# One-hot tiles of a histogram on one Trainium2 core, laid out with the lanes side by side instead of the eight columns

## The chip, the cores and the metric

The kernel runs on one core of one Trainium2 chip. Its time is the device time of one launch in microseconds (us). Before the change it was 2878.41 us, the median of three runs (2878.17 to 2881.36).

## The reference

Two layers are computed on `x` (10000 x 128, f32). The first is a graph layer over a dense 10000 x 10000 matrix:

```python
h = item_feat @ W_item.T + b_item
x = x + relu(adj @ h + (layernorm(x) @ W_user.T + b_user))
```

The second takes the rows of the result and a list of 524288 edges (`src`, `dst`, drawn from 0 to 32767), runs a small graph attention on 16 values a node, and picks two of four experts for every row:

```python
e = leaky_relu(a_src[src] + a_dst[dst])          # per head
alpha = exp(e - segment_max(e, dst)) / segment_sum(...)
agg = segment_sum(h[src] * alpha, dst)
scores = layernorm(agg).mean(heads)              # top 2 of 4 experts
out = sum over experts of gate * (gelu(y @ W1 + b1) @ W2 + b2)
```

Only 10000 of the 32768 node numbers exist as rows of `x`, so a source number of 9999 or more reads the last row ("clamped"). All clamped edges of one destination carry the same message; it is enough to count them. That count, one number for each of the 10000 destinations, is what the changed lines produce.

## The kernel before

The rows are cut into 20 batches of 512. Stage one (to about 1830 us of the span) is `adj @ h`: for each batch, 18 chunks of `adj` columns (`CHUNKS`, four or five blocks of 128 columns each) come in by DMA into `raw` from the queues of SP and ACT, VectorE turns each by 32 x 32 blocks (`turned`, L986), and TensorE multiplies the turned chunk by `h_items` in f32 (L764, two matmul records for one 128-column block). Three buffers of `raw` and two of `turned` couple the three. Around these stand the layer norms of the batch (L919 to L940 on VectorE, short transposes and a projection on TensorE).

Into the same loop VectorE and TensorE do the edges. In batches 0 to 12 VectorE sorts out the edges in `prep_steps`, a step or two behind each chunk, and a clamped edge gets a lane (destination modulo 128, `lane_bf`) and a block number (destination divided by 128, plus 128 so that it matches a constant, `blk_bf`). GpSimd meanwhile writes the other edges into lists by 480 indirect DMAs (L679).

In batches 13 to 19 (`HIST_FROM = 13`) the clamped edges are counted. They stand in 1472 columns of 128; `HG = 8` columns make one group, so there are 184 groups, 26 in each of the batches 13 to 18 and 28 in batch 19. For one group

- VectorE (`onehots`, L945 to L956) first waits until TensorE has used the buffer (`s_hist`), then compares the eight lanes of each partition with the numbers 0 to 127 (L952, 1024 results, bf16) and the eight block numbers with 0 to 79 (L954, 640 results);
- TensorE (`histogram`, L721 to L728) waits for that pair (`s_hot`) and does eight matmuls, one for each column: the 128 x 128 one-hot of the lanes is the stationary operand, the 128 x 80 one-hot of the blocks the moving one, and all sum into `hist_ps`.

Both one-hots are double buffered (`idx % 2`). On both engines the order is written out by hand: behind chunk `c` come the one or two groups that fall to it, then chunk `c + 1`. So a long pair on VectorE holds up the turning of the next chunk, and a long set of eight matmuls holds up the next chunk's product.

In memory `hot_lane` is `[partition, buffer, lane, column]`: the eight columns lie side by side, and the 128 lanes of one column stand 8 elements (16 bytes) apart. `hot_blk` is laid out likewise. VectorE runs through both in the order of memory; TensorE reads both with a step of 16 bytes. L277 and L278 clear column 0 of one buffer once, for the matmul that opens the sum (L804).

After stage one comes the attention (about 1850 to 2540 us), where TensorE's granted clock is 0.50, and then the experts, up to the end. The attention uses the counts; nothing else of it depends on these lines.

Of the kernel before, what the change touches and what calls it, by code (L numbers as in the profile page):

```python
# [8 lines left out]
BF16 = mybir.dt.bfloat16  # L9
# [3 lines left out]
P = 128  # L13
# [63 lines left out]
def adj_ffn_kernel(nc, x, adj, item_feat, W_item, b_item, W_user, b_user, W_gat, att_src, att_dst, b_gat,  # L77
# [39 lines left out]
    NBLK = NB * BATCH // P  # L117
    TPB = 6
    CAP = TPB * P
    HG = 8  # L120
# [17 lines left out]
    with ExitStack() as ctx:  # L138
# [28 lines left out]
        def psb(name, shape, dt=F32):  # L167
            return prep.enter_context(nc.sbuf_tensor(name, shape, dt))
# [11 lines left out]
        iota_col = psb("iota_col", [P, VH])  # L180
        iota_tail = psb("iota_tail", [P, NBLK, HG], BF16)
        tri = psb("tri", [P, P])
        hot_lane = psb("hot_lane", [P, 2, P, HG], BF16)
        hot_blk = psb("hot_blk", [P, 2, NBLK, HG], BF16)
        lane_bf = psb("lane_bf", [P, VC], BF16)
        blk_bf = psb("blk_bf", [P, VC], BF16)
        nval = psb("nval", [P, 5])
# [3 lines left out]
        hist_ps = prep.enter_context(nc.psum_tensor("hist_ps", [P, NBLK], F32))  # L191
# [18 lines left out]
        def prep_steps(dve, v):  # L210
# [5 lines left out]
            def step(ins, width=0):  # L216
                n[0] += 1
                ins.then_inc(s_prep, 1)
                yield 0.1 + width / 960.0
                dve.wait_ge(s_prep, n[0])  # L220
# [41 lines left out]
            for h in range(2):  # L262
# [11 lines left out]
            yield from step(v.tensor_scalar(work, dst_i, LO_BITS, None, ALU.logical_shift_right), VC / 2)  # L274
            yield from step(v.scalar_tensor_tensor(out=blk_bf[:, :], in0=clamped, scalar=float(P), in1=work,
                                                   op0=ALU.mult, op1=ALU.add), VC)
            yield from step(v.memset(hot_lane[:, 0, :, 0], 0.0))  # L277
            yield from step(v.memset(hot_blk[:, 0, :, 0], 0.0))  # L278
            v.nop().then_inc(s_z, 1)


# [72 lines left out]
        def run_prep(steps, budget):  # L354
# [7 lines left out]
            return True  # L362

        prep_chain = prep_steps(nc.vector, nc.vector)


# [184 lines left out]
        with one:  # L551
# [168 lines left out]
            def _(pe):  # L720
                def histogram(g0, n, c):  # L721

                    for idx in range(c * n // NCH, (c + 1) * n // NCH):
                        pe.wait_ge(s_hot, g0 + idx + 1)
                        for j in range(HG):
                            mm = nc.tensor.matmul(hist_ps[:, :], hot_lane[:, idx % 2, :, j], hot_blk[:, idx % 2, :, j],  # L726
                                                  start=False, stop=False, skip_group_check=True)
                        mm.then_inc(s_hist, 1)  # L728

# [22 lines left out]
                def body(i, par, hist=None):  # L752
# [7 lines left out]
                    for c, nb in enumerate(CHUNKS):  # L760
                        pe.wait_ge(s_turn, i * NCH + c + 1)
                        t = turned[:, c % NT, 0:GR * 32 * nb].rearrange("p (g b r) -> p g b r", g=GR, b=nb)
                        for b in range(nb):
                            mm = nc.tensor.matmul(acc[par][:, 0:cols], h_items[:, COFF[c] + b, :], t[:, 0:cols // 32, b, :],  # L764
                                                  start=False, stop=False, skip_group_check=True)
                        mm.then_inc(s_mm, 1)
                        if hist is not None:
                            histogram(*hist, c)
                        if c == 2 and not first:
                            turn_r(i)  # L770
                        if c == 5:
                            pe.wait_ge(s_u, i + 1)
                            wait(pe, s_utc, i)
                            for k in range(4):
                                mm = nc.tensor.transpose(u_ps[:, k, :], u[:, k, :], ident[:, :])
                            mm.then_inc(s_ut, 1)
                        if c == 10 and not first:
                            turn_y(i)
                        if c == 12 and not first:
                            project(i)  # L780
# [18 lines left out]
                with pe.Fori(0, (HIST_FROM - 1 - BASE_AFTER) // 2) as k:  # L799
# [1 line left out]
                    body(k * 2 + BASE_AFTER + 2, 0)  # L801

                pe.wait_ge(s_z, 1)
                nc.tensor.matmul(hist_ps[:, :], hot_lane[:, 0, :, 0], hot_blk[:, 0, :, 0], start=True, stop=False,  # L804
                                 skip_group_check=True).then_inc(s_hist, 2)
                with pe.Fori(0, (NB - 1 - HIST_FROM) // 2) as k:
                    body(k * 2 + HIST_FROM, 1, (k * (2 * HIST_N), HIST_N))
# [100 lines left out]
            def _(dve):  # L908
                v = nc.vector
# [35 lines left out]
                def onehots(g0, n, c):  # L945

                    for idx in range(c * n // NCH, (c + 1) * n // NCH):

                        dve.wait_ge(s_hist, g0 + idx + 1 if not isinstance(g0 + idx, int) or g0 + idx else 2)
                        at_g = (g0 + idx) * HG  # L950
                        key = slice(at_g, at_g + HG) if isinstance(at_g, int) else bass.ds(at_g, HG)
                        v.tensor_tensor(hot_lane[:, idx % 2, :, :], lane_bf[:, key].unsqueeze(1).broadcast_to([P, P, HG]),  # L952
                                        iota_lane[:, :, :], ALU.is_equal)
                        v.tensor_tensor(hot_blk[:, idx % 2, :, :],  # L954
                                        blk_bf[:, key].unsqueeze(1).broadcast_to([P, NBLK, HG]),
                                        iota_tail[:, :, :], ALU.is_equal).then_inc(s_hot, 1)  # L956

# [7 lines left out]
                def body(i, par, hist=None):  # L965
# [11 lines left out]
                    for c, nb in enumerate(CHUNKS):  # L977
                        n = (LAST_COLS if last else BATCH) * nb
                        wait(dve, s_mm, i * NCH + c - NT + 1)
                        ld, piece = divmod(c, PER)  # L980
                        if piece == 0:
                            extra = 64 * (ld // NRAW + 1) if last else 0
                            dve.wait_ge(s_raw[ld % NRAW], (i * (NLD // NRAW) + ld // NRAW + 1) * 64 + extra)
                        groups = n // (32 * nb)
                        span = raw[:, ld % NRAW, 0:GR * 32 * LOADS[ld]].rearrange("p (g w) -> p g w", g=GR)
                        v.transpose(turned[:, c % NT, 0:n].rearrange("p (g w) -> p g w", g=groups),  # L986
                                    span[:, 0:groups, piece * nb * 32:(piece + 1) * nb * 32]).then_inc(s_turn, 1)
                        if hist is not None:
                            onehots(*hist, c)
                        else:  # L990
                            prepare(i)
                        if c == 1:
                            dve.wait_ge(s_x[par], half(i, par) * 16 + 16 + (16 if last else 0))
                            spread(xt[:, par, :, :], 0)
                        if c == 3:
                            invert(0, 1 if first else i * 2)
                        if c == 6 and not first:
                            x1_stats(i, 1 - par)
                        if c == 9 and not first:
                            invert(1, i * 2 + 1)  # L1000
# [1054 lines left out]
```

## Time and profile before

| | before |
|---|---|
| median of the runs | 2878.41 us |
| profiled execution, its own time | 2877.14 us |
| span in the trace | 2874.2 us |
| VectorE busy | 2218.2 us (77%) |
| TensorE matmul busy | 2426.2 us (84%) |
| the six batches 13 to 18 | 1118.84 to 1747.86 us of the span |

The span is the time from the first to the last instruction on the core; the profiled execution is 2.9 us longer. A busy TensorE is not one at its peak, since its matmuls are pipelined and their ends are modelled: where the pace of matmuls matters it is taken from the starts of consecutive ones. The last part of the chain that ended last is the experts; what stage one takes moves everything behind it.

### The profile page before, as it was taken

Reading aid. Unit: us, or ns where it says so; the run is one execution under the profiler, and the core shown is the slowest. Engines: PE = TensorE matmul, PEld = TensorE weight load, DVE = VectorE, ACT = ScalarE, POOL = GpSimd, SP = SyncE. Lnnn points to the kernel's source line nnn. Section 1 sums busy time; section 2 is a strip of 40 time slices with the busy share of each in tenths; the row PEclk is TensorE's granted clock in tenths of the full one; section 3 lists DMA queues with packets and bytes.
Section 4 is the critical chain, followed back from the end, with each engine's and each line's share of the span. In section 5 each row is a group of like instructions: output and inputs, shape, how many; then the busy total and the mean of one; then the engine's idle time right before and its main releaser. Section 6 shows DMA issues by size and latency. Waiting matters only on the chain. (4 is left out here: it accounts for less than half of the span.)

```text
span 2874.2 us, 36696 instructions
## 1 busy us (share of the span) xinstructions
PE 2426.2 (84%) x9539; PEld 1287.4 (45%) x9539; DVE 2218.2 (77%) x4018; ACT 452.4 (16%) x714; POOL 1044.7 (36%) x1027
## 2 busy tenths in 40 slices
PE   4699899999989999999999999455666556669999
PEld 3233334444434344655655667422233223346666
DVE  7799999998989997776776777467788778873333
ACT  3000000000000000000000000023333223333332
POOL 4100000000000005777777774277777777500000
PEclk9799999999999999999999999755555555579999
DMA  5899999999999999888888887411111111111111
GB/s 122 214 255 275 261 256 269 275 290 271 292 250 273 266 279 258 207 202 207 211 206 196 217 201 159 99 25 39 32 32 32 32 42 32 7 45 46 53 44 46
DMA packets 872031, 468.26 MB, mean 163 GB/s; under 512 B 83233, under 2 KB 863601, under 8 KB 871362
## 3 DMA queue, kind: packets, MB, share of 16 engines
q1 hardware_dynamic: 434146, 241.47, 34.3%
q10 hardware_dynamic: 406432, 216.32, 29.1%
q0 software_dynamic: 31296, 8.92, 3.3%
q14 instruction: 125, 1.02, 0.1%
q8 instruction: 32, 0.52, 0.1%
HBM read 449.33 MB, written 17.20 MB: 162 GB/s over the span
## 5 line engine op out<-in xcount | busy, mean ns | idle before, releaser
L764 PE MATMUL acc<-turned,h_items 128*128 128x512 f32 (+1 forms) x3120 | 1389.3, 595 | 76.6 <-DVE turned L986 75.7
L764 PEld LDWEIGHTS acc<-turned,h_items 128*128 128x128 f32 x3120 | 581.8, 193 | 771.6 <-issue 584.5
L986 DVE STREAM_TRANSPOSE turned<-raw 128x2048 f32<-128x2048 f32 (+3 forms) x360 | 876.7, 2435 | 53.5 <-DMA raw<-in_adj_dram 37.7
L679 POOL DMA_INDIRECT edge_lists<-pay,slot x480 | 495.1, 1031 | 1038.5 <-DVEq L346 873.0
L1184 POOL DMA_INDIRECT gath<-node_table,source_now x480 | 490.2, 1021 | 157.5 <-issue 140.1
L1434 DVE CUSTOM_DVE_ANT_0 junk<-as_rows,maskT 128x384 bf16<-128x384 f32 x640 | 312.8, 553 | 22.8 <-PE as_rows L1224 21.1
L1224 PE MATMUL as_rows<-asT,part_sel 12*128 12x384 bf16 x640 | 259.9, 506 | 13.2 <-DVE mx L1434 13.2
L1202 PE MATMUL turned_ps<-identb,as_cut 128*12 128x128 bf16 x480 | 61.1, 308 | 231.0 <-DVE as_cut L1339 208.9
L952 DVE TENSOR_TENSOR hot_lane<-lane_bf,iota_lane 128x1024 bf16<-128x1024 bf16 x184 | 123.9, 674 | 168.2 <-PE hist_ps L726 167.8
L1698 DVE SCALAR_TENSOR_TENSOR x1u<-experts,gate_now,x1u 128x128 f32<-128x128 f32 x316 | 110.6, 351 | 182.4 <-PE experts L1589 174.0
L726 PEld LDWEIGHTS hist_ps<-hot_blk,hot_lane 128*128 128x128 bf16 x1472 | 212.2, 146 | 64.4 <-issue 55.6
L726 PE MATMUL hist_ps<-hot_blk,hot_lane 128*128 128x80 bf16 x1472 | 240.4, 328 | 0.0
L1589 PE MATMUL experts<-w_sb,hidden 128*128 128x128 f32 x1264 | 163.8, 283 | 0.0
L1575 PE MATMUL hid<-yTu,w_sb 128*128 128x512 f32 (+1 forms) x320 | 149.1, 591 | 10.6 <-DMA yTu<-normed_columns 10.6
L1589 PEld LDWEIGHTS experts<-w_sb,hidden 128*128 128x128 f32 x1264 | 148.7, 193 | 18.1 <-issue 18.1
L1202 PEld LDWEIGHTS turned_ps<-identb,as_cut 128*12 128x12 bf16 x480 | 44.3, 124 | 245.2 <-issue 123.4
L1224 PEld LDWEIGHTS as_rows<-asT,part_sel 12*128 12x128 bf16 x640 | 65.1, 112 | 192.7 <-DVE mx L1434 158.1
L1625 ACT ACTIVATE hidden<-hid,b_sb 128x512 f32<-128x512 f32 (+1 forms) x160 | 105.7, 677 | 187.6 <-PE hid L1575 183.5
L820 ACT ACTIVATE rT<-acc,bias_user 128x512 f32<-128x512 f32 x20 | 13.7, 687 | 519.3 <-issue 446.6
L1314 ACT ACTIVATE hot<-turned_ps 128x1024 bf16<-128x1024 bf16 x60 | 61.4, 1024 | 186.6 <-PE turned_ps L1214 186.6
L954 DVE TENSOR_TENSOR hot_blk<-blk_bf,iota_tail 128x640 bf16<-128x640 bf16 x184 | 89.1, 484 | 0.0
L1575 PEld LDWEIGHTS hid<-yTu,w_sb 128*128 128x128 f32 x320 | 55.9, 194 | 50.7 <-issue 39.3
(259 smaller groups left out, 1662.0 us busy)
## 6 DMA issues: line engine op xcount, KB each, us to landing
raw<-in_adj_dram SPq DMA_DIRECT2D x456, 256.0 KB
raw<-in_adj_dram ACTq DMA_DIRECT2D x456, 256.0 KB
raw<-in_adj_dram ACTq DMA_DIRECT2D x228, 320.0 KB
raw<-in_adj_dram SPq DMA_DIRECT2D x228, 320.0 KB
lane_bc<-edge_lanes SPq DMA_DIRECT2D x20, 768.0 KB, 4.1
edge_lists<-pay,slot POOLq DMA_INDIRECT x480
gath<-node_table,source_now POOLq DMA_INDIRECT x480
x_rows<-x ACTq DMA_DIRECT2D x20, 256.0 KB
```

The lines of the kernel that those rows point to most:

```text
L679: nc.gpsimd.indirect_dma_start(lists, bass.IndirectOffsetOnAxis(ap=slot[:, j:j + 1], axis=0), pay[:, j:j + 1], None, bounds_check=NBLK * C ...
L726: mm = nc.tensor.matmul(hist_ps[:, :], hot_lane[:, idx % 2, :, j], hot_blk[:, idx % 2, :, j], start=False, stop=False, skip_group_check=True)
L764: mm = nc.tensor.matmul(acc[par][:, 0:cols], h_items[:, COFF[c] + b, :], t[:, 0:cols // 32, b, :], start=False, stop=False, skip_group_che ...
L952: v.tensor_tensor(hot_lane[:, idx % 2, :, :], lane_bf[:, key].unsqueeze(1).broadcast_to([P, P, HG]), iota_lane[:, :, :], ALU.is_equal)
L986: v.transpose(turned[:, c % NT, 0:n].rearrange("p (g w) -> p g w", g=groups), span[:, 0:groups, piece * nb * 32:(piece + 1) * nb * 32]).th ...
L1184: nc.gpsimd.indirect_dma_start(gath[:, par, t, :], None, table, bass.IndirectOffsetOnAxis(ap=source_now[:, par, t:t + 1], axis=0), bounds_ ...
L1224: nc.tensor.matmul(as_ps[h][:, :], part_sel[:, h, :], asT[:, tri * TRI * P:(tri + 1) * TRI * P], start=True, stop=True).then_inc(s_as, 1)
L1434: v.tensor_tensor_reduce(out=junk[:, h, :], in0=as_ps[h][:, :], in1=maskT[:, tri * TRI:(tri + 1) * TRI, :].rearrange("q t p -> q (t p)"), ...
L1575: nc.tensor.matmul(hid_ps[f % NHID][:, 0:cols], w1_sb[:, e, k * P:(k + 1) * P], yTu[:, par, 0:cols], start=True, stop=True).then_inc(s_hid, 1)
L1589: mm = nc.tensor.matmul(out_ps[b % NOUT][:, e, :], hidden[:, par, e * HALVES + k, b * P:(b + 1) * P], w2_sb[:, e, k, :], start=False, stop ...
L1625: nc.scalar.activation(hidden[:, par, f, 0:cols], hid_ps[f % NHID][:, 0:cols], ACT.Gelu, bias=b1_sb[:, e, k:k + 1]).then_inc(s_gelu, 1)
L1698: ins = v.scalar_tensor_tensor(out=x1u[:, par, b, :], in0=out_ps[b % NOUT][:, e, :], scalar=gate_now[:, par, b, e:e + 1], in1=x1u[:, par, ...
```

## The change

The two one-hot tiles are declared with the last two axes exchanged, `[partition, buffer, column, lane]`. For TensorE the 128 lanes, and the 80 blocks, of one column are now adjacent. VectorE goes through the results in the order in which it did (lane by lane, eight columns inside), with the same two inputs, and so writes each result 128 elements (256 bytes) behind the one before for `hot_lane`, 80 elements (160 bytes) for `hot_blk`, eight times, and then starts again one element further on. Waits, numbers of instructions, buffers and sizes stay as they are.

```diff
-        hot_lane = psb("hot_lane", [P, 2, P, HG], BF16)
-        hot_blk = psb("hot_blk", [P, 2, NBLK, HG], BF16)
+        hot_lane = psb("hot_lane", [P, 2, HG, P], BF16)
+        hot_blk = psb("hot_blk", [P, 2, HG, NBLK], BF16)
...
-            yield from step(v.memset(hot_lane[:, 0, :, 0], 0.0))
-            yield from step(v.memset(hot_blk[:, 0, :, 0], 0.0))
+            yield from step(v.memset(hot_lane[:, 0, 0, :], 0.0))
+            yield from step(v.memset(hot_blk[:, 0, 0, :], 0.0))
...
-                            mm = nc.tensor.matmul(hist_ps[:, :], hot_lane[:, idx % 2, :, j], hot_blk[:, idx % 2, :, j],
+                            mm = nc.tensor.matmul(hist_ps[:, :], hot_lane[:, idx % 2, j, :], hot_blk[:, idx % 2, j, :],
...
-                nc.tensor.matmul(hist_ps[:, :], hot_lane[:, 0, :, 0], hot_blk[:, 0, :, 0], start=True, stop=False,
+                nc.tensor.matmul(hist_ps[:, :], hot_lane[:, 0, 0, :], hot_blk[:, 0, 0, :], start=True, stop=False,
...
-                        v.tensor_tensor(hot_lane[:, idx % 2, :, :], lane_bf[:, key].unsqueeze(1).broadcast_to([P, P, HG]),
+                        v.tensor_tensor(hot_lane[:, idx % 2, :, :].rearrange("p j l -> p l j"), lane_bf[:, key].unsqueeze(1).broadcast_to([P, P, HG]),
                                         iota_lane[:, :, :], ALU.is_equal)
-                        v.tensor_tensor(hot_blk[:, idx % 2, :, :],
+                        v.tensor_tensor(hot_blk[:, idx % 2, :, :].rearrange("p j b -> p b j"),
                                         blk_bf[:, key].unsqueeze(1).broadcast_to([P, NBLK, HG]),
                                         iota_tail[:, :, :], ALU.is_equal).then_inc(s_hot, 1)
```

No instruction changes its place on any engine. On VectorE, in the loop over batches 13 to 18 behind chunk 3, where `onehots` is followed by `invert`, the order of before (-) and of the change (+) reads:

```order
 L949 REGISTER_ALU
 L952 ISA
-L952 TENSOR_TENSOR hot_lane<-lane_bf,iota_lane 128x1024
-L954 REGISTER_ALU
-L954 TENSOR_TENSOR hot_blk<-blk_bf,iota_tail 128x640
+L952 TENSOR_TENSOR hot_lane<-lane_bf,iota_lane 128x128x8
+L954 REGISTER_ALU
+L954 TENSOR_TENSOR hot_blk<-blk_bf,iota_tail 128x80x8
 L931 REGISTER_ALU
 L932 RECIPROCAL rdev<-dev 128x4
```

Only the shape of the output differs: one run of 1024 (or 640) elements has become 128 (or 80) rows of eight, and the instructions in front and behind are the same.

## Rows read from the trace of the kernel before

**Rows 1.** The page's head: span, then busy us, share and instructions of each engine.
```profile
span 2874.2 us, 36696 instructions
PE 2426.2 (84%) x9539; PEld 1287.4 (45%) x9539; DVE 2218.2 (77%) x4018; ACT 452.4 (16%) x714; POOL 1044.7 (36%) x1027
```

**Rows 2.** Busy time by stretch: batch 12, then 13, 14, 15 with 16, 17, 18, 19.
```profile
core 0: us, PE busy (x) PEld busy (x) DVE busy (x) ACT busy (x) POOL busy (x), PEclk, DMA share, GB/s
1046.32:1118.84 72.52, 69.81 (x175) 30.66 (x174) 65.26 (x71) 5.84 (x14) 15.48 (x16) 1.00 1.13 277
1118.84:1228.65 109.81, 105.15 (x380) 61.67 (x379) 75.12 (x96) 5.84 (x14) 84.37 (x84) 0.97 0.89 216
1228.65:1336.12 107.47, 107.47 (x412) 65.26 (x410) 75.26 (x96) 5.84 (x14) 78.27 (x77) 1.00 0.86 208
1336.12:1544.52 208.40, 206.51 (x777) 124.31 (x776) 150.34 (x188) 11.67 (x28) 158.62 (x153) 0.99 0.85 206
1645.51:1747.86 102.35, 102.35 (x390) 61.85 (x389) 75.21 (x96) 5.83 (x14) 75.20 (x73) 1.00 0.82 196
1747.86:1828.00 80.14, 80.14 (x428) 67.55 (x427) 59.09 (x99) 5.85 (x14) 12.95 (x11) 1.00 0.58 125
```

**Rows 3.** VectorE's waits in batches 13 to 18: total us, times, longest.
```profile
DVE hot_lane L952 <- PE hist_ps L726: 151.7, 87, 3.0
DVE turned_rest L975 <- issue: 9.8, 2, 5.0
DVE turned L986 <- DMA raw<-in_adj_dram: 7.7, 1, 7.7
```

**Rows 4.** Groups of the page: count | busy us, mean ns | idle before, releaser.
```profile
L952 DVE TENSOR_TENSOR hot_lane<-lane_bf,iota_lane 128x1024 bf16<-128x1024 bf16 x184 | 123.9, 674 | 168.2 <-PE hist_ps L726 167.8
L954 DVE TENSOR_TENSOR hot_blk<-blk_bf,iota_tail 128x640 bf16<-128x640 bf16 x184 | 89.1, 484 | 0.0
L726 PEld LDWEIGHTS hist_ps<-hot_blk,hot_lane 128*128 128x128 bf16 x1472 | 212.2, 146 | 64.4 <-issue 55.6
L726 PE MATMUL hist_ps<-hot_blk,hot_lane 128*128 128x80 bf16 x1472 | 240.4, 328 | 0.0
```

**Rows 5.** TensorE by time at the end of batch 14: start, length, line, count.
```profile
1329.72 3.61 PE L764 MATMUL acc<-turned,h_items 128*128 128x512 f32 x8
1333.17 2.55 PE L726 MATMUL hist_ps<-hot_blk,hot_lane 128*128 128x80 bf16 x16
1335.54 1.04 PE L782 MATMUL acc<-uT,w_userT 128*128 128x512 f32 x2
```

**Rows 6.** Attention stage: busy by stretch (clock 0.50), a matmul set in it, its mean.
```profile
1900.00:2000.00 100.00, 61.12 (x384) 29.42 (x384) 78.26 (x307) 31.38 (x35) 76.09 (x77) 0.50 0.17 34
1964.45 1.41 PE L1248 MATMUL agg<-pay_cut,hot 128*128 128x60 bf16 x24
L1248 PE MATMUL agg<-pay_cut,hot 128*128 128x60 bf16 x480 | 28.1, 236 | 5.6 <-DVE pay_cut L1339 5.6
```

**Rows 7.** VectorE groups by shape, with columns as in rows 4.
```profile
L49 DVE TENSOR_REDUCE score<-tmp 128x320 f32<-128x1280 f32 x1 | 2.4, 2420 | 0.0
L29 DVE TENSOR_REDUCE col<-tmp 128x80 f32<-128x1280 f32 x1 | 1.5, 1486 | 0.0
L31 DVE TENSOR_TENSOR tmp<-tmp,col 128x1280 f32<-128x1280 f32 x1 | 1.5, 1493 | 0.0
L332 DVE TENSOR_TENSOR bufB<-bufB,bufA 128x480 f32<-128x480 f32 x1 | 0.7, 659 | 0.0
L308 DVE MEMSET bufB<- 128x480 f32 x1 | 0.5, 458 | 0.2 <-DVE bufB L307 0.2
L241 DVE TENSOR_TENSOR_SCAN bufB<-bufA 128x2048 f32<-128x2048 f32 x2 | 8.8, 4403 | 0.0
```

**Rows 8.** The clearing of one column, by line: shortest, middle, longest ns.
```profile
L277 DVE MEMSET hot_lane<- x1: 165/165/165, 492.8 to 492.8; 128x128 bf16 x1
L278 DVE MEMSET hot_blk<- x1: 125/125/125, 493.3 to 493.3; 128x80 bf16 x1
```

**Rows 9.** Busy time by short stretch around a batch boundary, columns of rows 2.
```profile
1337.00:1340.00 3.00, 1.39 (x3) 0.46 (x4) 3.00 (x2) 0.00 (x0) 2.36 (x3) 1.00 0.03 3
1340.00:1344.00 4.00, 4.00 (x7) 1.57 (x6) 4.00 (x5) 0.00 (x0) 3.39 (x3) 0.57 0.80 223
```

## The prediction

> **What bounds the kernel now.** The head of the page comes first [rows 1]: TensorE is the busiest engine and VectorE is next, but the changed lines work only in batches 13 to 19, so the shares of the whole span say little. I therefore read the busy time batch by batch [rows 2]. Batch 12, without one-hots, takes 72.5 us; batches 13 to 18 run from 1118.84 to 1747.86, which is 629.0 us for six, or 104.8 us each. In them TensorE is busy for nearly the whole stretch at a granted clock of 0.97 to 1.00, while VectorE is busy for 75.2 us of each. Next come VectorE's waits in the same stretch [rows 3]: it waits 151.7 us, 25 us a batch, for TensorE to give a one-hot buffer back. All else that stops it is 9.8 + 7.7 us, 2.9 us a batch. So TensorE is the bound here, and VectorE has a reserve of some 27 us a batch, a good 1 us for each of the 26 groups.
>
> Last the pace of TensorE [rows 5]. Eight f32 matmuls of a chunk take from 1329.72 to 1333.17, 0.431 us each; the 16 histogram matmuls behind them take 2.37 us, 0.148 us each. With 156 of the first and 208 of the second, a batch has 67.3 + 30.8 us of them, and some 5 us of others, near the 103 us that TensorE is busy. The histogram is thus worth up to 31 us a batch on the engine that sets the pace.
>
> **TensorE's part: what the change takes away.** 128 weights and 80 moving columns are now adjacent. The nearest row with adjacent bf16 operands is the attention's L1248, 128 weights and 60 columns at a granted clock of 0.50 [rows 6]: 24 matmuls in 1.41 us, of which 0.236 us is the last one's own length, so (1.41 - 0.236) / 23 = 0.051 us a matmul. For 80 columns that is 0.068 us at this clock and 0.034 us at the full one. The other end is the present 0.148 us, if the step of 16 bytes was not what made it long. I take 0.034: the row has the same kind of operands and runs faster at half the clock. That is 208 x 0.114 = 23.7 us a batch off TensorE, leaving it some 79 us. The two bounds on the saving are 0 and 23.7 us.
>
> **VectorE's part: what the change adds.** The 184 pairs take 674 + 484 = 1158 ns each now [rows 4]; from the two sizes the slope is 190 / 384 = 0.495 ns an element, so two elements leave in the time that one takes in an f32 addition: L31 and L332 give (1493 - 659) / 800 = 1.04 ns an element and 159 ns beside it [rows 7]. With a stepped output pairs can no longer be written as one word, so I expect at least that single rate. What a step costs beyond it no row shows for a write of this size, and I bound it.
>
> - Below: the clearing of a column writes bf16 with a step of 16 bytes, 128 elements in 165 ns and 80 in 125 [rows 8], 0.83 ns an element; the adjacent clearing L308 has the same slope, (458 - 165) / 352 = 0.83 [rows 7]. So this step cost nothing, and the floor is 159 + 1.04 n: 1224 + 825 = 2049 ns a pair, 0.89 us more than now. (Below the present cost there is no row at all; that the two-at-a-time rate survives is kept as a rival.)
> - Middle: L49 reads with a step of 16 bytes and takes 2420 ns where L29 with as many adjacent elements takes 1486 [rows 7]. That is (2420 - 159) / 1280 = 1.77 ns an element, giving 1971 + 1292 = 3263 ns a pair, 2.10 us more.
> - Above: the slowest rate of any one pass in these rows is the scan L241, (4403 - 159) / 2048 = 2.07 ns [rows 7]: 2279 + 1484 = 3763 ns, 2.61 us more.
>
> I take the middle. The clearing moves only 128 elements with a short step, 16 times shorter than the new one; L49 streams 1280 elements and is the row that is nearest in length.
>
> The Trainium skill speaks to both halves. "VectorE: DVE Perf Modes", section "What auto-detection actually checks", has the engine take two 16-bit elements a cycle only when every operand has a step of one; the 0.495 ns of [rows 4] agree for the adjacent case, and by that rule alone the sum would be that of the first rival. "Vector Engine (DVE) Microarchitecture Reference", section "5.2 Measured stream behaviour on trn2", adds a rule against this change: a destination that jumps with every element pays for it, 1.71 ns an element at 4 KiB and 2.5 ns at 24 words of 4 bytes. Rows 8 disagree at 16 bytes, and no run here shows 160 or 256 bytes; with 2.5 ns the sum would be an estimated 3311 us.
>
> **The sum.** VectorE in a batch of 26 pairs: 75.2 + 26 x 2.10 + 2.9 = 132.7 us, against some 79 for TensorE. The engine that sets the pace has changed, and the wait of 25 us is gone from VectorE; what is late next is TensorE, which waits for the pair and for the turned chunk queued behind it on VectorE. From 104.8 to 132.7 is 27.9 us, six times: 167 us. Batch 19 has 28 pairs with smaller chunks: VectorE is busy 59.1 us of its 80.1 us [rows 2]. Of the 21.0 idle, 167.8 - 151.7 = 16.1 are the wait for TensorE [rows 3, 4], so some 5 us stay: 59.1 + 58.8 + 5 = 123 us, 43 us more. Together 210 us.
>
> TensorE's clock adds a little. Around a batch boundary matmuls filled only 1.39 of 3.00 us, and in the next 4 us the granted clock was 0.57, so for most of them its lower level of 1.2 GHz [rows 9]. With VectorE needing 132.7 / 18 = 7.4 us a chunk, TensorE would pause in every chunk and its clock should fall. At the lower level its 79 us become 158, more than VectorE's 132.7; but then it hardly pauses, and back-to-back work stood at 1.00 [rows 2]. So it alternates, and I add 3 us a batch, 18 us, between ends of 0 and (158 - 132.7) x 6 = 152.
>
> The small edits cost nothing visible: the two clearings take 0.3 us once [rows 8], and no wait, DMA or queue is touched. GpSimd's scatters run beside it all the while and end with batch 18; attention and experts follow unchanged. So the span's execution of 2877.1 us (1.3 below the median of the runs) becomes 2877 + 210 + 18 = 3105 us.
>
> **Rivals.**
> 1. *The step costs nothing beyond the single rate* (faster). A pair costs 0.89 us more, VectorE comes to 75.2 + 23.1 + 2.9 = 101.2 us, under the present 104.8: -3.6 x 6 = -22 us; batch 19 becomes 59.1 + 24.9 + 5 = 89, +9 us. That is 2864 us, as long as TensorE's matmuls do get shorter; if they keep 0.148 us, both engines need about 100 us, and with two buffers between them I estimate 0 to +3 us a batch, up to 2905. For it: rows 8 and the reserve of 1 us a pair [rows 3]. Against: L49.
> 2. *A step costs a second element's time* (slower still). At the scan's 2.07 ns: 75.2 + 67.9 + 2.9 = 146 us, +41 x 6, and batch 19 at 137, +57: 303 us, 3180 us. It decides from about 2 ns an element. For it: nothing here writes with so wide a step; against: it is the rate of a scan, which carries a sum.
> 3. *The two-at-a-time rate survives* and TensorE's saving is all gained: the bound is VectorE's 75.2 + 2.9 = 78.1, -26.7 x 6 = -160, batch 19 59.1 + 5 = 64, -16: 2701 us. Against it: the order in which the results are written puts no two of them side by side.
>
> **How the numbers follow.** Forecast 0.45, rival 1 0.30, rival 2 0.22, rival 3 0.03. The forecast's own range is 3070 to 3150 (the clock's term, and 1.7 to 1.9 ns an element). To hold 8 in 10 it must reach down to rival 1 and up to most of rival 2: 2858 to 3190. 0.2% is about what a measurement of this kernel can tell from no change. Rival 1 splits into 0.16 faster, 0.06 within 0.2% and 0.08 slower, by how much of TensorE's saving is real; with rival 3 that makes 0.19 faster, 0.06 the same and 0.45 + 0.22 + 0.08 = 0.75 slower.
>
> **What would show it.** In the changed kernel's groups L952 should take some 1970 ns and L954 some 1290 (1224 and 825 by rival 1, 2280 and 1480 by rival 2). Sixteen histogram matmuls should take 0.6 to 1.1 us, by the clock, in place of 2.37. VectorE's wait for `hist_ps` should be gone and its busy time in batches 13 to 18 near 130 us each; TensorE should now wait for `hot_blk` and `turned`, at a clock below 1. If VectorE's pair costs below 2.1 us, or TensorE's sets stay at 2.4 us, the forecast is wrong in that step.

## The result and the profile after

The changed kernel takes 3822.68 us (median of four runs, 3817.55 to 3823.89) against 2878.29 us on the same chip: 1.328 times as long, 95% interval 1.325 to 1.330. The direction of the forecast was right, its size was not: 3105 us were forecast, with 3190 us as the upper end of the range.

The head of the page after the change answers to [rows 1]:

```profile
span 3819.9 us, 36696 instructions
PE 2561.8 (67%) x9539; PEld 1236.9 (32%) x9539; DVE 3347.3 (88%) x4018; ACT 452.6 (12%) x714; POOL 1654.9 (43%) x1027
```

The span is 945.7 us longer. VectorE has 1129 us more of busy time, and GpSimd 610 us more, though the change gives GpSimd nothing to do. The groups of the page, answering to [rows 4], name the instructions (count, then busy us and mean ns, then idle time before them and its releaser):

```profile
L952 DVE TENSOR_TENSOR hot_lane<-lane_bf,iota_lane 128x1024 bf16<-128x1024 bf16 x184 | 871.7, 4737 | 0.0
L954 DVE TENSOR_TENSOR hot_blk<-blk_bf,iota_tail 128x640 bf16<-128x640 bf16 x184 | 561.2, 3050 | 0.0
L726 PE MATMUL hist_ps<-hot_blk,hot_lane 128*128 128x80 bf16 x1472 | 105.3, 231 | 620.1 <-DVE hot_blk L954 620.1
```

A pair costs 7.8 us by these means, where 1.16 us stood before and 3.26 us was forecast. TensorE's histogram matmuls, which waited for nothing in [rows 4], now wait 620.1 us for the one-hots. Busy time by stretch, with the columns of [rows 2], for batch 13, batches 14 to 18, and batch 19 with what follows:

```profile
1119.13:1361.12 241.99, 127.45 (x392) 55.18 (x390) 234.69 (x96) 5.84 (x14) 212.74 (x97) 0.74 0.40 102
1361.12:2538.20 1177.08, 607.75 (x1940) 266.77 (x1940) 1173.68 (x472) 29.17 (x70) 878.41 (x371) 0.73 0.36 90
2538.20:2770.00 231.80, 100.65 (x413) 66.42 (x414) 230.57 (x99) 5.84 (x14) 0.00 (x0) 0.61 0.16 41
```

Batches 13 to 18 last 1419.1 us, 236.5 us each, against 104.8 before: 790 us more. VectorE is busy for 1173.68 of 1177.08 us in five of them. Batch 19, up to the first instruction of the attention on VectorE, takes 237.4 us against 84.8 (1747.86 to 1832.65 before), 152.6 us more. The two together are 943 of the 945.7 us.

The waits of the same stretch, 1119 to 2770 us, show that nothing else holds VectorE up. These are all of its waits for other engines and for the chunks (total us, times, longest):

```profile
DVE turned L986 <- DMA raw<-in_adj_dram: 6.4, 1, 6.4
DVE meanvar L924 <- DVE stats L919: 1.4, 9, 0.2
DVE turned L986 <- PE acc L764: 1.1, 1, 1.1
```

The 151.7 us of waiting for `hist_ps` in [rows 3] are gone. In TensorE's list stand `hot_blk` with 578.2 us and `turned` with 193.0 us (1120 to 2700 us). The page's durations overlap at their ends, so the pace is better read from the starts. VectorE at one pair, and GpSimd in the same microseconds (start, length):

```profile
1599.97 4.65 DVE L952 TENSOR_TENSOR hot_lane<-lane_bf,iota_lane 128x1024 bf16<-128x1024 bf16 x1
1604.26 3.05 DVE L954 TENSOR_TENSOR hot_blk<-blk_bf,iota_tail 128x640 bf16<-128x640 bf16 x1
1606.96 3.00 DVE L986 STREAM_TRANSPOSE turned<-raw 128x2560 f32<-128x2560 f32 x1
```

```profile
1598.78 0.98 POOL L679 DMA_INDIRECT edge_lists<-pay,slot  x1 [0.30 <-issue]
1600.06 7.65 POOL L679 DMA_INDIRECT edge_lists<-pay,slot  x1 [0.30 <-issue]
1608.02 0.98 POOL L679 DMA_INDIRECT edge_lists<-pay,slot  x1 [0.31 <-issue]
```

From start to start the pair is 4.29 + 2.70 = 6.99 us, 4.2 ns an element. With that price the prediction's own sum comes out: before, 0.61 + 0.40 = 1.01 us from start to start, so a batch is 75.2 + 26 x 5.98 + 2.9 = 233.6 us, and 236.5 was measured. The sum of VectorE's work was sound and one price in it was wrong. The GpSimd rows show a second effect: a scatter that begins as the pair begins is held until the pair has ended.

### The profile page after: what moved, and what is told of

Same layout as the page of the kernel before. It is cut to its first block and busy times, and to the rows that moved or that the text cites. A ratio compares the mean times of both kernels' runs of the same rounds, so it can differ in the third digit from the quotient of the medians.

```text
span 3819.9 us, 36696 instructions
## 1 busy us (share of the span) xinstructions
PE 2561.8 (67%) x9539; PEld 1236.9 (32%) x9539; DVE 3347.3 (88%) x4018; ACT 452.6 (12%) x714; POOL 1654.9 (43%) x1027
## 5 line engine op out<-in xcount | busy, mean ns | idle before, releaser
L764 PE MATMUL acc<-turned,h_items 128*128 128x512 f32 (+1 forms) x3120 | 1604.2, 671 | 265.5 <-DVE turned L986 264.4
L679 POOL DMA_INDIRECT edge_lists<-pay,slot x480 | 1102.7, 2297 | 1034.5 <-DVEq L346 873.2
L764 PEld LDWEIGHTS acc<-turned,h_items 128*128 128x128 f32 x3120 | 661.6, 220 | 1100.0 <-issue 696.1
L986 DVE STREAM_TRANSPOSE turned<-raw 128x2048 f32<-128x2048 f32 (+3 forms) x360 | 892.3, 2479 | 47.8 <-DMA raw<-in_adj_dram 33.5
L952 DVE TENSOR_TENSOR hot_lane<-lane_bf,iota_lane 128x1024 bf16<-128x1024 bf16 x184 | 871.7, 4737 | 0.0
L954 DVE TENSOR_TENSOR hot_blk<-blk_bf,iota_tail 128x640 bf16<-128x640 bf16 x184 | 561.2, 3050 | 0.0
L726 PE MATMUL hist_ps<-hot_blk,hot_lane 128*128 128x80 bf16 x1472 | 105.3, 231 | 620.1 <-DVE hot_blk L954 620.1
L726 PEld LDWEIGHTS hist_ps<-hot_blk,hot_lane 128*128 128x128 bf16 x1472 | 78.3, 116 | 726.2 <-DVE hot_blk L954 723.0
```

The costliest lines, as they stand in the source:

```text
L679: nc.gpsimd.indirect_dma_start(lists, bass.IndirectOffsetOnAxis(ap=slot[:, j:j + 1], axis=0), pay[:, j:j + 1], None, bounds_check=NBLK * C ...
L726: mm = nc.tensor.matmul(hist_ps[:, :], hot_lane[:, idx % 2, j, :], hot_blk[:, idx % 2, j, :], start=False, stop=False, skip_group_check=True)
L952: v.tensor_tensor(hot_lane[:, idx % 2, :, :].rearrange("p j l -> p l j"), lane_bf[:, key].unsqueeze(1).broadcast_to([P, P, HG]), iota_lane ...
L954: v.tensor_tensor(hot_blk[:, idx % 2, :, :].rearrange("p j b -> p b j"), blk_bf[:, key].unsqueeze(1).broadcast_to([P, NBLK, HG]), iota_tai ...
```

## The experiments

Where one time is given it is that of a single run; the kernel before took 2879 to 2880 us on the same chips.

### What a stepped write costs

Into the kernel before a table of single VectorE instructions is put at the start, on three buffers that are free there. Each writes the results of `is_equal` in another order; the one shaped as in the change is the eighth (`rows` walks lane by lane over eight columns that lie 256 bytes apart):

```diff
+                def rows(t, j, l):
+                    return t[:, 0:j * l].rearrange("p (j l) -> p l j", j=j)
...
+                link(v.tensor_tensor(ob[:, 0:1024], ab[:, 0:1024], bb[:, 0:1024], EQ))
+                link(v.tensor_tensor(rows(ob, 512, 2), seq(ab, 512, 2), seq(bb, 512, 2), EQ))
...
+                link(v.tensor_tensor(rows(ob, 8, 128), seq(ab, 8, 128), seq(bb, 8, 128), EQ))
```

> The kernel before, with 25 VectorE instructions put ahead of its work that write zeros' comparisons into a scratch tile with different steps; the rest is unchanged, and only the length of each of these instructions is read. In the changed kernel one write costs about 4.2 ns an element, at steps of 256 and of 160 bytes alike. Theory A (every 2-byte element written alone costs about four cycles, whatever the step): all bf16 rows with a step of 4 bytes or more take about 4.2 ns an element, f32 rows much less (1.0 to 1.8 ns). Theory B (it is the distance): steps of 4 to 16 bytes stay near 1.04 ns, as the clearing with 16 bytes did, and the price rises to 4.2 ns somewhere up to 160 bytes, for f32 as for bf16, and also where nothing is returned to. Theory C (it is the return: the same eight places come again after eight elements, and a write waits for the last one to its line): at 256 bytes the price falls with the number of columns, 8.4 ns with 4 columns, 4.2 with 8, 2.1 with 16, 1.04 with 32, and a step that never returns costs 1.04 to 1.8 ns. My forecast's 1.77 ns would have been right for all three only if none of them holds.

The timeline of VectorE (start, length): L554 adjacent, L555, L556, L557, L561 with steps of 4, 8, 16 and 256 bytes, L562 two columns and L565 32 columns at 256 bytes, L568 the same with f32, L570 a stepped read, L571 a memset and L572 a copy with the change's order of writing, L573 and L574 runs of two and four elements, L578 a plain step of 16 bytes that never returns, L579 the columns one by one with a repeated input element:

```profile
7.64 0.69 DVE L554 TENSOR_TENSOR bufC<-bufA,bufB 128x1024 bf16<-128x1024 bf16 x1
8.36 1.30 DVE L555 TENSOR_TENSOR bufC<-bufA,bufB 128x1024 bf16<-128x1024 bf16 x1
9.69 2.43 DVE L556 TENSOR_TENSOR bufC<-bufA,bufB 128x1024 bf16<-128x1024 bf16 x1
12.16 4.69 DVE L557 TENSOR_TENSOR bufC<-bufA,bufB 128x1024 bf16<-128x1024 bf16 x1
...
30.74 4.70 DVE L561 TENSOR_TENSOR bufC<-bufA,bufB 128x1024 bf16<-128x1024 bf16 x1
35.48 1.30 DVE L562 TENSOR_TENSOR bufC<-bufA,bufB 128x256 bf16<-128x256 bf16 x1
...
48.65 18.54 DVE L565 TENSOR_TENSOR bufC<-bufA,bufB 128x4096 bf16<-128x4096 bf16 x1
...
69.01 3.62 DVE L568 TENSOR_TENSOR bufC<-bufA,bufB 128x2048 f32<-128x2048 f32 x1
...
76.50 1.88 DVE L570 TENSOR_TENSOR bufC<-bufA,bufB 128x1024 bf16<-128x1024 bf16 x1
82.14 0.91 DVE L571 MEMSET bufC<- 128x1024 bf16 x1 [3.75 <-issue]
83.08 2.44 DVE L572 COPY bufC<-bufA 128x1024 bf16<-128x1024 bf16 x1
85.56 1.03 DVE L573 TENSOR_TENSOR bufC<-bufA,bufB 128x1024 bf16<-128x1024 bf16 x1
86.63 0.69 DVE L574 TENSOR_TENSOR bufC<-bufA,bufB 128x1024 bf16<-128x1024 bf16 x1
...
91.29 2.42 DVE L578 TENSOR_TENSOR bufC<-bufA,bufB 128x512 bf16<-128x512 bf16 x1
93.75 1.23 DVE L579 TENSOR_TENSOR bufC<-bufA,bufB 128x1024 bf16<-128x1024 bf16 x1
```

The time of the kernel (2976.24 us) is that of the table and says nothing more. L561 repeats the change's 4.7 us at the start of the kernel, far from any histogram. The price is the same at 16 and at 256 bytes, with two columns (4.5 ns an element, once the 0.16 us that an instruction takes beside its elements, [rows 7], is off) as with 32 (4.5 ns), and with a step that never returns (4.4 ns): neither the return nor a distance beyond 16 bytes makes it, so theories B and C fall and A holds from 16 bytes on. Below 16 bytes it shrinks in proportion: 1.1 ns at 4 bytes, 2.2 ns at 8. With 4-byte elements it is 1.7 ns, in runs of four bf16 (8 bytes) nothing. The memset pays nothing, the stepped read 1.7 ns.

A second table asks what the unit is. It adds steps of 6 and 12 bytes, and runs of two and four elements that are shifted by one element or not.

> A second table of VectorE writes ahead of the unchanged work of the kernel before; only their lengths are read. The first table gave 1.2 ns an element at a step of 4 bytes, 2.3 at 8, 4.4 to 4.6 from 16 to 256 bytes, whatever the return, and 1.7 ns for a whole 4-byte word at any step. Theory L (a part of a 4-byte word costs some 4.5 ns for each stretch of 16 bytes that is entered, a whole word 1.7 ns): steps of 6 and 12 bytes take 1.7 and 3.4 ns an element, 1.9 us for 1024 and for 512 of them; a run of two elements on a word's boundary takes 1.0 us for 512 runs, the same run one element further, over two halves of words, 2.4 us or more; an f32 output with a step takes 1.9 us for 1024 elements whether its inputs are bf16 or not, a bf16 output 4.7 us even from f32 inputs. Theory E (the price belongs to the 2-byte type of the instruction, not to the word): the shifted run costs what the aligned one does, and the f32 output from bf16 inputs costs 4.7 us as well.

L558 is 6 bytes, L559 12 bytes; L560 has 512 runs of two on a word boundary, L561 the same shifted by one element, L563 and L564 runs of four, shifted by one element and by two; in the change's order of writing L567 reads bf16 and writes f32, L568 reads f32 and writes bf16:

```profile
8.36 1.86 DVE L558 TENSOR_TENSOR bufC<-bufA,bufB 128x1024 bf16<-128x1024 bf16 x1
10.26 1.86 DVE L559 TENSOR_TENSOR bufC<-bufA,bufB 128x512 bf16<-128x512 bf16 x1
12.15 1.04 DVE L560 TENSOR_TENSOR bufC<-bufA,bufB 128x1024 bf16<-128x1024 bf16 x1
13.23 2.42 DVE L561 TENSOR_TENSOR bufC<-bufA,bufB 128x1024 bf16<-128x1024 bf16 x1
...
16.75 2.43 DVE L563 TENSOR_TENSOR bufC<-bufA,bufB 128x2048 bf16<-128x2048 bf16 x1
19.21 1.23 DVE L564 TENSOR_TENSOR bufC<-bufA,bufB 128x2048 bf16<-128x2048 bf16 x1
...
21.93 1.89 DVE L567 TENSOR_TENSOR bufC<-bufA,bufB 128x1024 f32<-128x1024 bf16 x1
23.86 4.70 DVE L568 TENSOR_TENSOR bufC<-bufA,bufB 128x1024 bf16<-128x1024 f32 x1
```

Runs of two on whole 4-byte words cost 1.04 us for 512 of them; shifted by one element, so that each leaves two words half filled, 2.42 us: (2.42 - 0.16) / 512 = 4.4 ns a run, in L563 too, where each run of four has a half word at both ends. Steps of 6 and 12 bytes cost (1.86 - 0.16) / 1024 = 1.66 and 3.3 ns, in the ratio of the bytes. The same bf16 inputs cost 1.89 us with an f32 output (L567), and f32 inputs 4.70 us with a bf16 output (L568), so the price goes with what is written. So a write that leaves a 4-byte word half filled costs 4.4 ns for every 16-byte stretch it goes into, whatever the number of such elements in it; theory L holds and theory E falls. Why the chip does so no run shows. The Trainium skill ("SBUF — State Buffer", section "Specifications (TRN2)") gives the memory lines of 16 bytes, with a penalty for crossing to a new one; the break at 16 bytes agrees with that unit. It also has ("Vector Engine (DVE) Microarchitecture Reference", section "5.2 Measured stream behaviour on trn2") full rate for runs of two or more adjacent 4-byte words that start on an 8-byte boundary, and 1.71 ns for a destination that hops 4 KiB at every word. L574 agrees with the first, though L564 keeps the full rate 4 bytes off such a boundary too; L568 of the first table, with 1.7 ns at 256 bytes, agrees with the second. The 4.4 ns belong to words written by half.

### One tile alone in the new layout

Only `hot_lane` gets the new layout and is written with the step; `hot_blk` stays.

```diff
-        hot_lane = psb("hot_lane", [P, 2, P, HG], BF16)
+        hot_lane = psb("hot_lane", [P, 2, HG, P], BF16)
...
-                            mm = nc.tensor.matmul(hist_ps[:, :], hot_lane[:, idx % 2, :, j], hot_blk[:, idx % 2, :, j],
+                            mm = nc.tensor.matmul(hist_ps[:, :], hot_lane[:, idx % 2, j, :], hot_blk[:, idx % 2, :, j],
```

> Only hot_lane, the stationary operand, has the changed layout and is written with the step; hot_blk stays as before. By the occupancy seen in the changed kernel (4.29 us from the start of L952 to that of L954, and 0.40 us for hot_blk as before) a pair costs 4.69 us: 75.2 + 26 x 3.68 + 2.9 = 174 us a batch, and the time about 3380 us (3330 to 3430), if each stepped write has its price alone. Theory X (the step of the weights is what makes TensorE's 0.148 us): the histogram matmuls come down to about 0.034 us at the full clock. Theory Y (it is the step of the moving operand): they stay near 0.148 us.

It took 3435.87 us. The page's groups, and TensorE's eight matmuls of two groups by time:

```profile
L952 DVE TENSOR_TENSOR hot_lane<-lane_bf,iota_lane 128x1024 bf16<-128x1024 bf16 x184 | 860.2, 4675 | 0.0
L954 DVE TENSOR_TENSOR hot_blk<-blk_bf,iota_tail 128x640 bf16<-128x640 bf16 x184 | 127.2, 691 | 0.0
L726 PEld LDWEIGHTS hist_ps<-hot_blk,hot_lane 128*128 128x128 bf16 x1472 | 159.5, 115 | 393.2 <-DVE hot_blk L954 337.9
```

```profile
1505.41 1.31 PE L726 MATMUL hist_ps<-hot_blk,hot_lane 128*128 128x80 bf16 x8
1509.37 1.31 PE L726 MATMUL hist_ps<-hot_blk,hot_lane 128*128 128x80 bf16 x8 [2.65 <-DVE hot_blk L954]
```

A batch takes 176.2 us (174 expected), so the two prices add up as in the table. Of the 56 us above the expected 3380, 31 us are a wait of VectorE for the lists that GpSimd writes. The matmul keeps (1.31 - 0.32) / 7 = 0.141 us, its last one's own 0.32 us taken off, and keeps it at a granted clock of 1.00 (the set at 1505.41) as at 0.50 (the one at 1509.37). So the 16-byte step of the moving operand is enough to hold it there, and theory X falls: the changed kernel's sets are short only because `hot_blk` moved too. The weights' step does cost something of its own: their load took 146 ns [rows 4] and takes 115 here. No run has adjacent columns with stepped weights, so whether that load alone would hold the matmuls near 0.146 us is not shown.

### TensorE's gain without VectorE's price

VectorE writes as before, TensorE reads adjacent slices of what is there (the counts are then not those of the columns).

```diff
-                            mm = nc.tensor.matmul(hist_ps[:, :], hot_lane[:, idx % 2, :, j], hot_blk[:, idx % 2, :, j],
+                            mm = nc.tensor.matmul(hist_ps[:, :], hot_lane[:, idx % 2, :, :].rearrange("p l j -> p (l j)")[:, j * P:(j + 1) * P],
+                                                  hot_blk[:, idx % 2, :, :].rearrange("p b j -> p (b j)")[:, j * NBLK:(j + 1) * NBLK],
```

> VectorE writes as before (in the order of memory); only TensorE reads 128 and 80 adjacent elements of the same tiles, so the counts are not those of the columns. It prices TensorE's half of the change alone. If the step of 16 bytes was what made the 0.148 us of a histogram matmul (theory 1), sixteen of them take about 0.8 us instead of 2.55, the wait of VectorE for hist_ps nearly goes, VectorE at about 78 us a batch becomes the bound, and the time is about 2700 us (2680 to 2740). If the pace has another cause (theory 2), the time stays at 2878 us.

It took 2818.48 us, not the expected 2700. The batches did shorten, to 85.6 us each (513.5 us for six) and not to 78: VectorE still waits 31.8 us in them for `hist_ps`. What the attention needs then was not there. VectorE by time, and GpSimd's scatters (shortest, middle, longest ns, and first and last start):

```profile
1771.93 0.41 DVE L1009 TENSOR_SCALAR source<-source 128x480 int32<-128x480 int32 x1 [70.17 <-DMA bufA<-edge_lists]
```

```profile
L679 POOL DMA_INDIRECT edge_lists<-pay,slot x480: 971/980/2012, 1103.1 to 1757.2; - x160
```

In the kernel before the last scatter starts at 1758.4 us, and the attention at 1832.65. Now the scatters end where they ended, and VectorE waits 70.17 us for the lists. So a gain in the histogram can bring no more than some 1832.65 - 1771.93 = 61 us: behind TensorE and VectorE stands GpSimd as the third bound, and it costs nothing before only because the others are later.

### Adjacent for both

The writes can be made adjacent if VectorE goes column by column. Then the key of a column is one element repeated 128 times, and the table of numbers repeats for every column:

```diff
-                        v.tensor_tensor(hot_lane[:, idx % 2, :, :], lane_bf[:, key].unsqueeze(1).broadcast_to([P, P, HG]),
-                                        iota_lane[:, :, :], ALU.is_equal)
+                        v.tensor_tensor(hot_lane[:, idx % 2, :, :], lane_bf[:, key].unsqueeze(2).broadcast_to([P, HG, P]),
+                                        iota_lane[:, :].unsqueeze(1).broadcast_to([P, HG, P]), ALU.is_equal)
```

> Layout and TensorE's half as in the change, but VectorE writes column by column, in the order of memory (no step on the output); the number of a lane is one element that is read 128 times. If the loss lies in the step of the output alone (theory 1), a pair costs the single rate, about 1.2 + 0.8 us, VectorE comes to about 101 us a batch and the time to 2864 us (2840 to 2890), 0.5% under the kernel before. If the adjacent layout or the exchange of TensorE's and VectorE's part in a bank costs something by itself (theory 2), it stays above 3000 us.

2940.63 us, 1.022 times the time before (1.020 to 1.024), where 2864 was expected. The tables were made smaller in it, by 2912 bytes a partition, which moved `raw` to a place that is 32 bytes off a multiple of 64, counted from its old one. In batches 3 to 12, which have no one-hots, 831.08 us stand against 777.68 before, 53 us more:

```profile
345.02:1176.10 831.08, 752.15 (x1798) 321.35 (x1796) 741.28 (x740) 58.42 (x140) 19.29 (x20) 0.98 1.19 256
```

A second version stores each key twice, so that a pair of results reads a pair of keys and every operand runs with steps of one element:

```diff
-        lane_bf = psb("lane_bf", [P, VC], BF16)
+        lane_bf = psb("lane_bf", [P, VC, 2], BF16)
...
+                        v.tensor_tensor(hot_lane[:, idx % 2, :, :].rearrange("p j (l t) -> p j l t", t=2),
+                                        lane_bf[:, key, :].unsqueeze(2).broadcast_to([P, HG, P // 2, 2]),
```

> As the run before, but each lane and block number stands twice side by side, so that both inputs and the output have a step of one in their last dimension. Theory 1 (two elements a cycle need only unit steps and two elements in the last dimension): the pair costs what it did before, 0.69 + 0.48 us, TensorE's saving is all gained, VectorE at 78 us a batch is the bound and the time is about 2700 us (2680 to 2750). Theory 2 (rows of two elements break the rate): the pair costs the single rate and the time is that of the single-rate run, about 2864 us.

2880.39 us, ratio 1.0005 (0.9995 to 1.0015). The pair kept its 672 + 487 ns, but `raw` had moved here too (batches 3 to 12: 833 us), and the last scatter began at 1817.4 us with the lists 73.4 us late. Both were run again with the tiles sized so that `raw` lies where it lay (single key) or 6144 bytes, 12 x 512, behind that (doubled key). First the single key:

> The single-rate kernel again, with the two tables of constants kept in tiles of the old size, so that the tile raw, into which the matrix is loaded, lies at a multiple of 64 bytes again as in the kernel before; in the first single-rate and doubled runs it lay 32 bytes beyond one, and their batches 3 to 12, which the change does not touch, took 831 and 833 us instead of 778. Theory 1 (the shift of the load's target by 32 bytes took the 54 us): those batches take 778 us again, the batches 13 to 18 about 98 us each (VectorE is the bound), and the time is 2850 us (2835 to 2870), 0.5 to 1% under the kernel before. Theory 2 (column-by-column writing or smaller tables disturb the loads in another way): it stays near 2940 us.

Batches 3 to 12, then 13 to 18:

```profile
341.10:1119.31 778.21, 734.15 (x1796) 320.02 (x1795) 735.89 (x740) 58.39 (x140) 15.48 (x16) 0.98 1.10 272
1119.31:1711.67 592.36, 510.59 (x2326) 246.73 (x2325) 577.21 (x565) 35.02 (x84) 457.48 (x391) 0.98 0.87 219
```

The 53 us are back, a pair costs 1191 + 812 ns and a batch 98.7 us (98 expected), so the single rate of the first rival is right as a price. Yet the time is 2887.77 us, ratio 1.0031 (1.0019 to 1.0044), not the expected 2850: beside the longer pairs the scatters took 1178 ns each instead of 1031, and VectorE waited 43.7 us for lists that came at 1843 us. Now the doubled key:

> The doubled-key kernel again with raw at a multiple of 64 bytes. If the 32 bytes took its gain (theory 1), the early batches are as before, the pair costs VectorE what it cost before, and the end of stage one moves up by over 100 us; but then VectorE waits for the edge lists, since GpSimd's 480 scatters last until about 1758 us of the span whatever these lines do: about 60 us are gained and the time is 2818 us (2805 to 2830), as with TensorE's read alone. If the scatters do not bound it (theory 2), it is 2700 to 2770 us. If the alignment is not the cause (theory 3), it stays at 2880 us.

2812.59 us, ratio 0.977 (0.975 to 0.979), so faster than both kernels. The page's groups:

```profile
L954 DVE TENSOR_TENSOR hot_lane<-lane_bf,iota_lane 128x1024 bf16<-128x1024 bf16 x184 | 123.1, 669 | 39.8 <-PE hist_ps L728 28.8 <-issue 9.9
L958 DVE TENSOR_TENSOR hot_blk<-blk_bf,iota_tail 128x640 bf16<-128x640 bf16 x184 | 89.0, 484 | 1.1 <-issue 1.1
L728 PE MATMUL hist_ps<-hot_blk,hot_lane 128*128 128x80 bf16 x1472 | 73.4, 202 | 0.0
```

VectorE pays nothing more than before and TensorE's matmuls are the short ones. A batch takes 511.54 / 6 = 85.3 us, and VectorE then waits 75.6 us for the lists: the bound of the previous section, reached. Starting the scatters earlier should move it, so last the share of edge work that VectorE may do behind each chunk of batches 0 to 12 is raised, and the scatters' inputs are ready sooner:

```diff
-            PREP_US = 0.8
-            RANK_US = 0.9
+            PREP_US = 1.1
+            RANK_US = 1.3
```

> The doubled-key kernel (2812.6 us) with larger shares of VectorE's edge work behind each chunk in batches 0 to 12 (1.1 and 1.3 us instead of 0.8 and 0.9), so that GpSimd's scatters can start earlier. Theory 1 (their start sets the end of stage one there, since VectorE waited 75.6 us for the lists): the scatters start at 1000 to 1060 us of the span instead of 1098 and the time falls to 2750 to 2790 us. Theory 2 (VectorE is full in those batches, so they grow by as much as the work that is moved, and the scatters start no earlier): 2800 to 2830 us.

2799.56 us, ratio 0.972 (0.971 to 0.974), at the lower edge of the second expectation and the best of all. The scatters run from 1064.0 to 1716.1 us, 32 us earlier at their start, and the wait for the lists is gone; but batch 13 starts at 1168.31 instead of 1116.19 us, so batches 0 to 12 gave back 52 us, the cost that the second theory names.

### The moved tile

That an address costs 53 us was a guess from two kernels. Put ahead of `raw` in the kernel before, a spare tile that nobody uses tests it alone, 32 bytes and then 64 bytes a partition (`[P, 32]`):

```diff
+        psb("spare", [P, 16], BF16)
```

> The kernel before, with a spare tile of 32 bytes ahead of raw and no other edit. Theory 1 (a load's target that lies 32 bytes off a multiple of 64 makes the load slower): the batches 3 to 12 take about 830 us instead of 778, the loads fall from about 270 to 253 GB/s there, and the time is about 2935 us (2915 to 2960). Theory 2 (it is not the address): 2878 us.

> The kernel before with a spare tile of 64 bytes ahead of raw, so raw lies at a multiple of 64 bytes, but not of 128 or 512. With 32 bytes the batches 3 to 12 took some 847 us instead of 778 and the run 2965 us. Theory 1 (a multiple of 64 bytes is enough): 2878 us. Theory 2 (it must be a multiple of 128 or 512): again 2935 to 2965 us.

They took 2965.2 and 2956.9 us, the first above its expected range: batches 3 to 12 cost 79 us more than before and not 53. Batches 3 to 12 and VectorE's wait for `raw` (340 to 1100 us) with 32 bytes:

```profile
348.36:1204.85 856.49, 760.82 (x1798) 323.63 (x1796) 743.15 (x740) 58.37 (x140) 19.41 (x20) 0.97 1.17 248
```

```profile
DVE turned L987 <- DMA raw<-in_adj_dram: 86.0, 69, 5.9
```

The loads run at 248 instead of 272 GB/s (778.21 us at the old address, above), and VectorE waits 86.0 us for them against 25.3 us before. With 64 bytes it is 849.8 us and 78.4 us, so a shift by 64 bytes is no better; whether 128 or 256 would be stays open, and so does whether it is `raw` itself or a tile behind it, since the spare moves all that follow.

## Why the prediction was wrong

**The failed step is the price of a stepped write.** The prediction took 1.77 ns an element, from the middle of three bounds; 4.2 to 4.5 ns were measured. Each bound failed for a reason of its own. The floor, the clearing [rows 8], is a memset, and a memset does not pay: L571 of the first table writes 1024 elements in the order of the change in 0.91 us. The middle, L49 [rows 7], reads with a step and writes adjacent f32: a read price, which L570 has at 1.7 ns too, so the agreement with 1.77 was about reading and not writing. The top, the scan, was called the slowest rate of any pass in the rows, and that is no upper bound on an operation that none of them contains: every row was a write of adjacent elements, of whole words, or a memset. The honest reading was that no row but a memset showed a lone 2-byte write, and that the range was open above. In the sum, a batch came to 236.5 us in place of 132.7, six times 103.8 = 623 us, and batch 19 to 152.6 us more than before in place of 43, another 110: with the clock's 18 us taken off, which did not come, that is 715 of the 718 us between 3105 and 3822.7.

**The clock's term fell too.** TensorE's clock did drop: 0.73 over batches 14 to 18, and 0.50 and 0.96 in neighbouring stretches. But VectorE's list has no wait for TensorE worth the name (1.1 us), so 0 us were lost where 18 were added. No run shows whether it would have been owed with a pair at the forecast's price.

**GpSimd was costed at nothing.** That its scatters "run beside it all the while and end with batch 18" was read as cover. They are held by VectorE's one-hots, as the rows at 1600 us show: a scatter's issue grew from 980 ns to 7.65 us, beginning and ending with the pair, and the mean from 1031 to 2297 ns. The Trainium skill ("SBUF — State Buffer", section "🔬 SBUF: two separate sides") tells of a port pair that GpSimd shares with VectorE's operations on two inputs, when the GpSimd operation reads SBUF; one of them then blocks the other for a whole instruction. The rows agree: the scatter at 1608.02 lies within the turning L986, which has one input, and takes 0.98 us. So do all 110 scatters of this trace that lie within a turning (976 to 996 ns), while the 260 that begin inside a pair take 1.4 to 7.7 us. In the changed kernel it costs nothing, as the scatters end at 2361 us and stage one near 2772. But it voids the times of two rivals. The version with the rate that rival 3 needs took 2813 us, not its 2701 (its batches took 85.3 us and not 78.1, and the lists came 75.6 us late); the one with the single rate of rival 1 took 2888 us, not 2864, 0.3% more than the kernel before.

**What held.** VectorE became the engine that sets the pace, and the sum over its busy time gives 233.6 of 236.5 us a batch with the measured price. The wait for `hist_ps` went, and TensorE waits for `hot_blk` and `turned` at a clock below 1. The matmul's length was forecast at 0.034 us at the full clock and 0.068 at the lower one. TensorE by time, at a granted clock of 0.50 and of 0.96:

```profile
1400.52 0.71 PE L726 MATMUL hist_ps<-hot_blk,hot_lane 128*128 128x80 bf16 x8 [6.68 <-DVE hot_blk L954]
...
1420.80 0.46 PE L726 MATMUL hist_ps<-hot_blk,hot_lane 128*128 128x80 bf16 x8 [2.71 <-DVE hot_blk L954]
```

With the last one's own length off (0.266 and 0.202 us in the two stretches) they are (0.71 - 0.266) / 7 = 0.063 us and (0.46 - 0.202) / 7 = 0.037 us. The row taken from the attention [rows 6] was of the same operands, engine and operation, and it carried over; the rows taken for VectorE were not, and they did not.

## What to carry to other kernels

Before a layout is changed for the reader's sake, look at how the writer then fills each 4-byte word: lone 2-byte writes 16 bytes or more apart cost some 4.4 ns each here, nine times the adjacent rate, while doubling the narrow operand kept writes and reads adjacent at no cost on either engine. When the trace has no row of an operation, the slowest other row is not a bound; leave the range open on that side or weigh it by what makes the operation different. And before a gain is booked, look for the engine that is next in line, and keep the addresses of the tiles that DMAs fill: each ate a gain here.

## What the runs showed of the hardware that was not expected

- A bf16 write of an operation on two inputs that fills only half of a 4-byte word costs 4.4 ns for every 16-byte stretch it goes into. A copy in the same order (L572) takes 2.44 us for 1024 elements, half of the 4.70 us, and a memset 0.91 us; why stays open.
- A matmul with 80 moving columns of bf16 takes 0.141 to 0.148 us when these are 16 bytes apart, at a granted clock of 0.50 as at 1.00; with columns and weights adjacent it takes 0.063 and 0.037 us at 0.50 and 0.96. The load of 128 weights takes 146 ns with the step and 99 ns without it in the run that reads adjacent slices.
- GpSimd's issue of an indirect DMA that begins inside VectorE's two-input pair is held by it: 0.98 us became up to 7.66, while beside a one-input turning of 3.00 us it stayed at 0.98.
- Moving the tile that the loads fill, and those behind it, by 32 or 64 bytes slowed the loads from 272 to 248 GB/s in the 32-byte case and the kernel by 78 to 86 us.
